# Attention block with routed experts on one core: first part in unrolled halves of a batch, gates folded into output weights, another router

### What is the reference?

```python
h = _layernorm(x, axis=-1) * (1 + ca) + sa
x = x + ga * attention(h)
h = _layernorm(x, axis=-1) * (1 + cb) + sb
x = x + gb * experts(h)
```

### Which lines change?

The first part is unrolled over eight halves `i` and reordered; the buffers `qk_hi`, `qk_lo` exist twice, by the batch's parity (the second pair lies where `probs` will be), and each batch has its own `scratch_written`. The normalized rows move from DVE to ACT, as rstd * x + shift, with the shift made by two more operations on POOL. The value bias leaves DVE: since the attention weights of a row sum to one, it is folded with the output bias into one vector, and ACT copies the values instead. The addition of the two key terms moves from POOL to DVE. SP issues unit 0's loads behind batch 1's writes and unit 1's behind batch 2's, where before they followed batch 0. Nine weight DMAs instead of ten, in another order, four of them behind the silu.

The gate of the attention is multiplied into `wo` for each batch, and bias times gate is added to `x_sb` by POOL during units 0 to 7. With that the projection writes token rows directly (context as the stationary operand), so its evacuation on DVE, the second turning and the staging on POOL go. Contexts lie by batch and row. The four batches are unrolled and pipelined two deep; half of the router weights are turned, written and read back earlier. The router compares once (is_ge), masks earlier experts, subtracts the turned result and sums it, where it made two comparisons and two sums.

```diff
+        def shift_of(pool, b):
+            pool.wait_ge(S["rstd_ready"], b + 1)
+            nc.gpsimd.tensor_tensor(var_eps[:, b % B, :], moments[:, b % B, :, 0], rstd[:, b % B, :], ALU.mult
+                                    ).then_inc(S["shift_abs"], 1)
+            pool.wait_ge(S["shift_abs"], b + 1)
+            nc.gpsimd.tensor_scalar(shift[:, b % B, :], var_eps[:, b % B, :], -1.0, None, ALU.mult).then_inc(S["shift_ready"], 1)
...
+            def load_rows(b):
+                sp.dma_start(x_sb[:, NB * b:NB * (b + 1), :], x_v[:, b]).then_inc(S["x_loaded"], 16)
+            load_rows(0)
+            for b in range(1, B):
+                wait_alone(sp, S["x_loaded"], 16 * b)
+                load_rows(b)
...
+                    sp.wait_ge(scratch_written[w // G], 16 * SPLIT_DMAS)
...
-            save_batch(0)
-            sp.wait_ge(S["scratch_written"], 16 * SPLIT_DMAS + START)
-            sp.wait_ge(S["zeros_written"], 32)
-            sp.wait_ge(S["rows_set"], 1)
-            for u in range(2):
-                load_unit(u)
-            with sp.Fori(1, B) as b:
-                save_batch(b)
-            sp.wait_ge(S["scratch_written"], 16 * SPLIT_DMAS * B + START)
+            for b in range(B):
+                for k in range(2):
+                    save_half(b, k)
+                    if (b, k) == (1, 1):
+                        sp.wait_ge(S["zeros_written"], 32)
+                        sp.wait_ge(S["rows_set"], 1)
+                        load_unit(0)
+                    if (b, k) == (2, 1):
+                        load_unit(1)
...
+            save_expert_w(0)
+            sp.wait_ge(S["wlo_ready"], B)
             for e in range(E):
                 load_wb(0, e)
+            save_expert_w(1)
...
+            for b in range(3):
+                rstd_of(pool, b, b + 1)
+                shift_of(pool, b)
+            def keep_lo_of(i, s):
+                b, k = divmod(i, 2)
+                pool.wait_ge(S["hi_ready"], 2 * i + s + 1)
+                if b >= 2:
+                    pool.wait_ge(scratch_written[b - 2], 16 * SPLIT_DMAS)
+                nc.gpsimd.tensor_tensor(qk_lo[b % 2][:, s, k, :], qk_f[:, s, k, :], qk_hi[b % 2][:, s, k, :].bitcast(F32),
+                                        ALU.subtract).then_inc(S["lo_ready"], 1)
+            for i in range(2 * B):
+                pool.wait_ge(S["rope_read"], 2 * i + 1)
+                if i >= 2:
+                    pool.wait_ge(S["lo_ready"], 2 * (i - 2) + 1)
+                nc.gpsimd.tensor_tensor(qk_f[:, 0, i % 2, :], rot1[:, 0, :], rot2[:, 0, :], ALU.add).then_inc(S["qkf_ready"], 1)
+                if i == 1:
+                    rstd_of(pool, 3, 4)
+                    shift_of(pool, 3)
+                if i:
+                    for s in range(2):
+                        keep_lo_of(i - 1, s)
+            for s in range(2):
+                keep_lo_of(2 * B - 1, s)
...
+                if u < NCH:
+                    rows = x_sb[:, CB * u:CB * (u + 1), :]
+                    pool.wait_ge(S["bias_kept"], 1)
+                    nc.gpsimd.tensor_tensor(rows, rows, bias_rows[:, u // 2].unsqueeze(1).broadcast_to([P, CB, D]), ALU.add
+                                            ).then_inc(S["x_biased"], 1)
...
+            for b in range(B):
+                rstd_of(pool, b, B + b + 1)
+                shift_of(pool, B + b)
+                if b:
+                    h2_lo_of(b - 1)
+                weights_lo(b)
...
+            def norm_rows(i):
+                b, k = divmod(i, 2)
+                act.wait_ge(S["shift_ready"], b + 1)
+                if i >= 2:
+                    act.wait_ge(S["xt_done"], i - 1)
+                for a in range(CB):
+                    j = CB * k + a
+                    last = nc.scalar.activation(xn[:, k, a, :], x_sb[:, NB * b + j, :], ACT.Identity,
+                                                bias=shift[:, b, j:j + 1], scale=rstd[:, b, j:j + 1])
+                last.then_inc(S["xn_ready"], 1)
...
+            def keep_values(i):
+                b, k = divmod(i, 2)
+                act.wait_ge(S["v_proj"], i + 1)
+                nc.scalar.activation(v_all[:, G * b:G * (b + 1), CB * k:CB * (k + 1), :],
+                                     ps[:, 6 + k, :].rearrange("p (a g d) -> p g a d", a=CB, g=G), ACT.Copy
+                                     ).then_inc(S["v_evac"], 1)
...
+                    if b >= 2:
+                        act.wait_ge(scratch_written[b - 2], 16 * SPLIT_DMAS)
+                    nc.scalar.activation(qk_hi[b % 2][:, s, k, :], qk_f[:, s, k, :], ACT.Copy).then_inc(S["hi_ready"], 1)
...
+            for i in range(2):
+                norm_rows(i)
+            for i in range(2):
+                modulate(i)
+            act.wait_ge(S["w_loaded"], 16 * N_WEIGHT_DMAS)
+            for i in range(2 * B):
+                if i + 2 < 2 * B:
+                    norm_rows(i + 2)
+                keep_values(i)
+                if i:
+                    keep_hi_of(i - 1)
+                if i + 2 < 2 * B:
+                    modulate(i + 2)
+                if i < BUFS:
+                    row_pattern(i)
+            keep_hi_of(2 * B - 1)
+            act.wait_ge(S["gates_mm"], 1)
+            nc.scalar.activation(bias_rows[:].rearrange("p b d -> p (b d)"), ps[:, 1, :], ACT.Copy).then_inc(S["bias_kept"], 1)
+            act.wait_ge(scratch_written[1], 16 * SPLIT_DMAS)
+            act.wait_ge(scratch_written[3], 16 * SPLIT_DMAS)
...
             evacuate_ctx2(0)
             weights_hi(0)
-            with act.Fori(1, B) as b:
+            for b in range(1, B):
                 evacuate_ctx2(b)
+                weights_hi(b)
+                norm_rows2(b - 1)
+                if b > 1:
+                    router_exp(b - 2)
                 modulate_h2(b - 1)
-                weights_hi(b)
-                router_exp(b - 1)
+            norm_rows2(B - 1)
+            router_exp(B - 2)
             modulate_h2(B - 1)
             router_exp(B - 1)
...
+                dve.wait_ge(S["rope_read"], 2 * i + 2)
+                if i >= 2:
+                    dve.wait_ge(S["lo_ready"], 2 * (i - 2) + 2)
+                nc.vector.tensor_tensor(qk_f[:, 1, k, :], rot1[:, 1, :], rot2[:, 1, :], ALU.add).then_inc(S["qkf_k_ready"], 1)
+            wait_alone(dve, S["x_loaded"], 48)
+            norm_stats(dve, 2, 3)
+            for i in range(2 * B):
+                rotation(i)
+                if i == 0:
+                    wait_alone(dve, S["x_loaded"], 64)
+                    norm_stats(dve, 3, 4)
+            dve.wait_ge(S["gates_mm"], 1)
+            nc.vector.tensor_tensor(wo_gated[:], ps[:, 0, :].rearrange("p (b d) -> p b d", b=B),
+                                    wo_sb[:].unsqueeze(1).broadcast_to([P, B, D]), ALU.mult).then_inc(S["wo_gated_done"], 1)
...
-                chained(nc.vector.tensor_tensor(rank3[:], by_j, by_e, ALU.is_equal))
-                chained(nc.vector.tensor_tensor(rank3[:], rank3[:],
-                                                beforej[:].unsqueeze(1).broadcast_to([P, NB, E, E]), ALU.mult))
-                chained(nc.vector.reduce_sum(eqs[:], rank3[:], axis=X))
-                chained(nc.vector.tensor_tensor(rank3[:], by_j, by_e, ALU.is_gt))
-                chained(nc.vector.reduce_sum(chosen[:], rank3[:], axis=X))
-                chained(nc.vector.tensor_tensor(chosen[:], chosen[:], eqs[:], ALU.add))
-                chained(nc.vector.tensor_scalar(chosen[:], chosen[:], 1.5, None, ALU.is_lt))
+                chained(nc.vector.tensor_tensor(less, by_j, by_e, ALU.is_ge))
+                chained(nc.vector.tensor_tensor(earlier, less, beforej[:, :, 0:E].unsqueeze(1).broadcast_to([P, NB, E, E]),
+                                                ALU.mult))
+                chained(nc.vector.tensor_tensor(less, earlier, earlier.rearrange("p n e j -> p n j e"), ALU.subtract))
+                chained(nc.vector.reduce_sum(chosen[:], less, axis=X))
+                chained(nc.vector.tensor_tensor(chosen[:], chosen[:], beforej[:, :, E].unsqueeze(1).broadcast_to([P, NB, E]),
+                                                ALU.is_lt))
...
+            second_norm_stats(1)
+            for b in range(B):
+                read_logits(b)
+                router(b)
+                if b + 2 < B:
+                    second_norm_stats(b + 2)
+                if b % 2:
+                    keep_turned_weights(b // 2)
...
+            for i in range(2 * B):
+                project(i)
+                if i + 2 < 2 * B:
+                    turn_rows(i + 2)
+            for n, gates in enumerate((mod[:, GA, :], bias_gated[:])):
+                pe.wait_ge(S["bias_read"], 2)
+                for b in range(B):
+                    last = mm(ps[:, n, b * P:(b + 1) * P], gates[:, b:b + 1].broadcast_to([P, P]), identf[:], start=True, stop=True)
+            last.then_inc(S["gates_mm"], 1)
...
+            for b in range(2):
                 turn_ctx2(b)
```

(24 more changed lines are left out.)

455 lines of the change are left out of this document (167 added, 288 removed).

### What does the profiler show before the change?

How to read it: one execution, slowest core, us unless ns; L and a number is a source line. 1 busy time by engine, 2 the same in 40 slices (tenths; PEclk the granted TensorE clock), 3 DMA queues, 4 the chain that set the end, 5 groups by cost and what they waited for, 6 DMA issues and landing times.

```text
span 970.8 us, 15704 instructions
## 1 busy us (share of the span) xinstructions
PE 812.1 (84%) x5406; PEld 471.0 (49%) x5406; DVE 704.5 (73%) x1136; ACT 531.8 (55%) x1002; POOL 369.0 (38%) x382
## 2 busy tenths in 40 slices
PE   4767788889888898888988887665799999999997
PEld 3433333333333333333333333444578778778775
DVE  4868688788887878788878731786577777777776
ACT  3221267666776667666667675242355555555553
POOL 3674111122111221112111122743566666667664
PEclk9987599999999999999999999775799999999999
DMA  6486401111011110111001000000512222222210
GB/s 202 145 248 195 151 16 36 36 36 36 2 36 36 37 29 8 36 37 36 22 16 37 3 2 1 1 0 5 127 55 79 65 69 66 70 65 65 72 36 11
DMA packets 33257, 54.03 MB, mean 56 GB/s; under 512 B 4784, under 2 KB 14640, under 8 KB 32688
## 3 DMA queue, kind: packets, MB, share of 16 engines
q1 hardware_dynamic: 31312, 50.48, 18.4%
q10 hardware_dynamic: 1888, 2.80, 0.9%
HBM read 37.40 MB, written 15.34 MB: 54 GB/s over the span
## 4 chain that ended last, share of the span: by engine, by line
PE 41%; POOL 18%; issue 14%; DVE 14%; ACT 8%; DMA 2%; SPq 2%; ACTq 1%; POOLq 0%; DVEq 0%
POOL gw_f L513 16%; PE ps L1022 14%; PE ps L1044 11%; DVE neg L755 9%; PE ps L986 8%; ACT probs L571 6%; PE ps L992 2%; PE ps L1007 1%; DMA k_split<-qk_lo 1%; SPq L328 1%; DVE xn L291 1%; PE ps L957 1%; ACT k L534 1%; DMA beforej<-in_before 1%; PE ps L1102 1%
## 5 line engine op out<-in xcount | busy, mean ns | idle before, releaser
L755 DVE TENSOR_REDUCE neg<-ps 128x2 f32<-128x1024 f32 (+2 forms) x320 | 351.5, 1117 | 97.5 <-PE ps L992 60.3
L571 ACT ACTIVATE probs<-ps 128x512 f32<-128x512 f32 (+2 forms) x640 | 320.4, 555 | 178.5 <-PE ps L1044 172.1
L452 POOL TENSOR_SCALAR_AFFINE_SELECT probs<-probs 128x512 f32<-128x512 f32 x128 | 81.2, 634 | 422.7 <-ACT probs L571 422.7
L513 POOL TENSOR_TENSOR gw_f<-g_f,wb 128x512 f32<-128x512 f32 x128 | 187.5, 1480 | 105.5 <-DVE g_f L887 92.3
L1044 PE MATMUL ps<-q,k 64*128 64x512 f32 (+3 forms) x768 | 150.4, 416 | 44.6 <-ACT probs L571 44.2
L986 PE MATMUL ps<-k,q 64*128 64x512 f32 (+2 forms) x640 | 145.5, 451 | 29.6 <-DVE neg L755 27.0
L1022 PE MATMUL ps<-probs,v_unit 128*32 128x512 f32 (+3 forms) x1536 | 168.0, 510 | 0.4 <-POOL probs L452 0.2
L892 DVE TENSOR_TENSOR g_lo<-gw_f,g_hi 128x512 fp32r<-128x512 f32 x128 | 117.1, 915 | 57.4 <-ACT g_hi L638 57.0
L1044 PEld LDWEIGHTS ps<-q,k 64*128 64x128 f32 x768 | 69.0, 190 | 127.7 <-ACT probs L571 120.6
L638 ACT ACTIVATE g_hi<-gw_f 128x512 fp32r<-128x512 f32 x128 | 80.9, 632 | 77.5 <-POOL gw_f L513 70.7
L986 PEld LDWEIGHTS ps<-k,q 64*128 64x128 f32 x640 | 63.0, 193 | 110.5 <-DVE neg L755 55.8
(11 more groups left out here) (109 smaller groups left out, 738.7 us busy)
## 6 DMA issues: line engine op xcount, KB each, us to landing
wb<-expert_w SPq DMA_DIRECT2D x64, 256.0 KB, 3.2
q<-q_split SPq DMA_DIRECT2D x64, 104.0 KB
k<-k_split SPq DMA_DIRECT2D x64, 96.0 KB
q_split<-qk_hi SPq DMA_DIRECT2D x16, 256.0 KB, 3.2
k_split<-qk_hi SPq DMA_DIRECT2D x16, 256.0 KB, 3.4
x_sb<-in_x SPq DMA_DIRECT2D x4, 512.0 KB, 4.9
q_split<-qk_lo SPq DMA_DIRECT2D x8, 256.0 KB, 3.4
k_split<-qk_lo SPq DMA_DIRECT2D x8, 256.0 KB, 3.5
```

The costliest lines, as they stand in the source:

```text
L452: nc.gpsimd.affine_select(out=tile, in_=tile, compare_op=ALU.is_ge, fill=0.0, base=0, pattern=[[0, G], [1, P]], channel_multiplier=-1).the ...
L513: nc.gpsimd.tensor_tensor(gw_f[:, f % AHEAD, :], g_f[:, f % AHEAD, :], wb[:, f // 2, :], ALU.mult).then_inc(S["gw_done"], 1)
L571: nc.scalar.activation(probs[:, q % BUFS, heads[0]:heads[-1] + 1, off:], ps[:, at % SCORE_RING, 0:len(heads) * (CH - off)].rearrange("p (h ...
L755: nc.vector.tensor_reduce(dst, src, axis=X, op=ALU.max, negate=True).then_inc(S["emptied"], 1)
```

### What were the times without the change?

| what | before |
|---|---|
| median of three runs | 974.08 us |
| the profiled execution, its own time | 972.87 us |
| its span, first to last instruction | 970.8 us |
| busy share of the span: PE, DVE, ACT, POOL | 84%, 73%, 55%, 38% |
| mean granted TensorE clock | 0.938 |
| DMA moved | 54.03 MB |

### What did the forecast say?

Bound by ACT's wait for a copy buffer in the first part and a ring of waits between attention and experts. -20.0 - 27.7 = -47.7 against 972.87 gives 925.2, plus 1.2 for the median: 926.4 us; range 915 to 942.

### Did it help?

Faster: a run takes 3.9% less time than it did.

The changed kernel took 939.09 us (median of four runs, 931.9 to 946.92) where the kernel before took 973.14 beside it. Runs over 1.5% above the fastest of their kernel count as slow and the ratios leave them out, here the one of 946.92; the median of the other three is 934.67, the ratio 0.961, 95% interval 0.956 to 0.965. Run once more in another comparison it took 931.78 (six runs, 929.6 to 935.24) against 974.80: ratio 0.956, interval 0.952 to 0.959. Forecast was 926.4, a gain of 47.7; measured are 34 (38 by the three runs) and 43. The kernel before varies by 3 us among its first four runs, the changed one by 15, and its mean clock goes with it: 0.942 at 931.9 us, 0.931 at 946.92.

The account below looks back on a forecast made before the run.

Parts of the forecast that it names:

- case (a): Whole kernel: TensorE paces the first part, a ring of waits the stage between attention and experts; 926 us, chance 0.62.
- (c): Between attention and experts: low TensorE clock and VectorE slowed beside POOL, gain -18.9 instead of -27.7; 935 us, chance 0.16.
- First part, -20.0: Start to first score-maxima reduction: paired buffers remove ACT's waits, TensorE paces; reduction at 61.2 instead of 81.20 us.
- ACT's excess: First part, first three halves: ACT's added pattern rows make it outlast TensorE, costing 1.7 us.
- 28.2 behind the first reduction as before: End of the first part: first exponential follows the first reduction by an unchanged 28.2 us, at 89.4 us.
- Nothing in the first part: First part: key addition on VectorE contends with GpSimd but costs nothing, since VectorE has a us to spare.
- Rival (d): Attention: TensorE's clock stays low through later units, 22.4 us more a unit; 994 us at three, chance 0.02.
- Middle, -27.7: Last context to first down product: shorter ring and earlier weights cut 88.4 to 60.7 us.
- 4 x 0.5 us: Routers between attention and experts: the turned comparison's new subtraction takes its longer time beside GpSimd, 0.5 us in each of four.
- The ring: Between attention and experts: additions, statistics, rstd and shift, rows, exponential, router tail; 11.1 us a batch where 17.05 was.
- (b): First part: saves of the copies pace it, first exponential at 93.6 us, 4.2 us lost; 931 us, chance 0.18.
- (e): Whole kernel: nothing gained, the two stalls reappear elsewhere, within 3 us; chance 0.02.

Follow-up runs that it names:

- again: Second profile of the changed kernel, nothing edited, from its repeat measurement: profile 931.62 us, median of six runs 931.78 us.
- the first profile: Profile of the changed kernel's longest run among its first four, nothing edited: 946.92 us.
- The early load: Changed kernel plus a one-column exponential on ScalarE during the wait for the last saves, so the exponential table loads there: 936.78 us.
- the low halves last: Changed kernel with GpSimd making the low halves of all four batches' expert weights behind the last shift, not between batches: 937.10 us.

### Why was the prediction right or wrong?

*Direction and range.* Faster, and inside the range of 915 to 942 with both medians; case (a) came nearest in mechanism, with a piece of (c) in the middle. The sign "units longer than 31 us would make the prediction wrong" was badly chosen: such units came, five of them in *again*, but the kernel before has three.

*First part, -20.0.* Right: -18.1 in the first profile and -20.1 in *again* at the first exponential. First projection forecast at 16, it came at 15.2 to 16.7, in part by luck: the rows began at 10.3 and not at 12.1, but eight of them and not four stood ahead of the first `h_t`, and TensorE was released by VectorE's addition to the bias columns (`cols`, L727), which is queued behind the statistics of the second load of `x`. First reduction 61.2, it came at 59.3 to 62.5 in the executions with this first part. Saves were to start at 28.5 and to end at 79 to 80; they started at 28.43 (26.44 in *again*) and the last landed at 80.1 (79.5).

The rows were costed at 0.35 us; eight took 3.18 (0.40 each). By this the estimate of 0.41 that the prediction made from the Trainium skill, ScalarE: Activation LUTs, Rules for kernel authors, agrees with the trace better than the interpolation did; no time on the path could be seen to hang on it. ACT's excess was forecast at 1.7 and came out at 1.9 within the halves, though the prediction's own figures (5.95 less 4.9, three times) make 3.2 and it does not say why it took less.

"28.2 behind the first reduction as before" failed: 29.9, since the exponential's table, formerly loaded during a wait, was now loaded behind TensorE's scores. The early load shows the 1.28 us; the other 0.4 of the 1.7 stay open. "Nothing in the first part" on the key addition held within the projection: the eight took 1.35 us on average in *again*, above the 0.7 to 1.2 assumed, and TensorE, busy 95%, did not wait for it. It did not hold at the end: the last one, 1.50 us beside POOL, stands between the last rotation and the first reduction, which followed TensorE's last projection by 3.5 us where 2.6 were costed.

*Attention, 0.* The units of 30.3 us held, bias additions included. What was added, 3.0 us in *again*, is the clock: five units of 31.6 to 31.8 us instead of three of 31.7 (one of these, 298.18 to 329.90 us in the kernel before, stands at a mean clock of 0.95, a unit of 30.3 at 1.00). Rival (d) took the 1.00 of one later unit for all of attention; the clock of the kernel before has short falls there too.

*Middle, -27.7.* Direction and ring right, the size not: -21.8 in *again*, -20.5 in the first profile. The failing step is the term for collisions in the routers: "4 x 0.5 us", given to the turned subtraction alone and left out of the sum. Router 0, costed at 4.8 us (19.2 to 24.0), took 8.5, of which 3.0 are shown to be POOL's weight subtraction (its logits came 1.5 us earlier than forecast, so it ended 2.2 late). Every 128x512 operation of router 0 with two inputs in SBUF took about 1 us more, the turned one from 1.09 to 2.06, while the additions with one input in PSUM (1.29 for two, with and without POOL's subtraction beside them) took no longer. The rule cited from the Trainium skill, SBUF — State Buffer, Who interferes with whom, is what the trace shows, in both directions: POOL's 0.20 us shift multiplication took 1.06 where VectorE's turned subtraction ran. The ring, forecast at 11.1, is 12.56: rstd and shift 3.5 for 3.0, rows 3.1 for 2.8, the router's tail 1.55 for 1.0. By the last router this had added 3.4 us more, 5.6 in all of the 5.9 that are missing.

The turned subtraction was thought to be a 0.69 us operation; it takes 1.07 to 1.09 alone, and a whole undisturbed router 5.25 us (router 0 with the low halves last) where 4.5 to 4.8 were costed. Two slips stand in the sum itself: the last router is given 5.4 us (48.4 to 53.8) without a reason, and the terms behind it add up to 60.3, not 60.7.

*Experts, unchanged.* Right for the work, but a run can lose 2.4 us a chunk for up to five chunks. The kernel before does not show it in its profile. Rival (d) had such a loss of clock in attention, not in the experts, and had it too dear: the nearest thing, the 17.1 us at 1.2 GHz in the last unit, made that unit 4.1 us longer, not 22.4. Rivals (b) and (e) did not come: the first exponential follows the first reduction by 29.9 us in both profiles, behind TensorE's scores, wherever the saves end; with one buffer alone it is 31.8, behind TensorE's scores as well, the last save having landed at 84.4.

### What carries over to other kernels?

Cost a ring link by link, then cost the next ring too: the exponential taken out of a 12.5 us ring gave under 1 us, since VectorE's own work came to 11.7, 2.2 of it collisions; moving a batch's share of that work into an idle stretch gave 5. Where a GpSimd operation runs beside VectorE, look for VectorE operations with both inputs in SBUF and cost each at its collided time, small ones too. Look in the trace for where a table load stands: behind a wait it is on the path (1.28 us here), and a one-column operation of the same function ahead of the wait takes it off.

### What had not been expected of the hardware

The two levels of TensorE's clock divide the runs of one kernel: with identical instruction counts, chunks took 37.5 us at a mean clock of 0.95 or 35.1 at 1.00, none, two, three or five of them in a row, and 17 us of the last unit ran at 1.2 GHz in two of the profiles (after and the early exponential) and in the others not. TensorE waits 1.5 to 2.4 us at each chunk's end but the last. In the first profile a wait of 2.3 us stands ahead of each of the three falls, but one of 2.34 us at 803.2 us had no fall behind it, nor had one of 2.36 us in the kernel before, and filling the wait did not bring the spread below that of *again*. What starts and ends such a row of chunks stays open. A 128x64 multiplication of 0.22 us took 0.69 beside POOL's subtraction, a 128x64 comparison 1.02 for 0.28.
